# Input weighting and joined tables moved to GpSimd, with the front of an eight-core kernel reordered

## The edit

GpSimd takes the scaling of the joined tables from ScalarE, and the four products of inputs and weights from VectorE. TensorE adds the input products between column means 3 and 5, and the joined products after them, ahead of batch 0. ScalarE takes Tanh and a Sin on one element (which brings the table load) before it waits for the turns; the scaled rotation tables and the copies of column sums move too. The PSUM banks of the batches go from order 0, 1, 6 to 1, 6, 0, late column means start at batch 0, and the statistics of the last block lose a step.

```diff
@@ -47,10 +47,10 @@
 EPS = 1e-5
 SCALING = 32 / RK
 LATE_BANK = 5
-LATE_BATCHES = {1: (0,), 2: (1,), 3: (2,)}
-LATE_PLACED = (3,)
-
-LATE_AHEAD, LATE_BEHIND, LATE_LAST = (4, 5), (6,), (7,)
+LATE_BATCHES = {0: (0,), 1: (1,), 2: (2,), 3: (3,)}
+LATE_PLACED = (4,)
+
+LATE_AHEAD, LATE_BEHIND, LATE_LAST = (5,), (6,), (7,)
 WO, LB = A, A + 1
 LAST_PAIR0 = (NL - 1) * C + 4
 
@@ -65,7 +65,7 @@
 NB = H // BLOCK
 
 
-ROTATED = (0, 1, 6)
+ROTATED = (1, 6, 0)
 JOINED = 5
 WEIGHTED = 3
 WMEAN = 3
@@ -467,13 +467,30 @@
                 b = STATISTICS[i]
                 tt(rsk[:, 3, b], rsk[:, 2, b], powers[:, 0, b], ALU.pow).then_inc(s_krs, 1)
 
+            pool.wait_ge(s_low, 1)
+            for n in ON_TENSOR:
+                m = min(n, H - 1 - n)
+                first = turn_t[:, :, :, 1:1 + m]
+                for at, part in ((0, cos_t), (2, sin_t)):
+                    ins = tt(tmp_s[:, at:at + 2, :, 0:m], first,
+                             part[:, :, n:n + 1].unsqueeze(1).broadcast_to([P, 2, NL, m]), ALU.mult)
+                ins.then_inc(s_parts, 1)
+
             g.dma_start(lbh[:], lora_b).then_inc(w_hi_l, 16)
+
+            pool.wait_ge(s_x, 32)
+            pool.wait_ge(s_weight, 1)
+            wide_w = [x.unsqueeze(2).broadcast_to([P, H, C]) for x in (w_re, w_im)]
+            for part, (straight, crossed) in enumerate(((x1s, x2s), (x2s, x1s))):
+                tt(xw[:, part], straight[:], wide_w[0], ALU.mult).then_inc(s_xt, 1)
+                tt(xt[:, part], crossed[:], wide_w[1], ALU.mult).then_inc(s_xt, 1)
 
 
             pool.wait_ge(s_seed, 2)
             g.memset(fine_d[:, :, 1, :, 0:NEAR], 0.0).then_inc(s_none, 1)
 
             pool.wait_ge(s_seed, 4)
+            pool.wait_ge(s_xw, 1)
             g.dma_start(woh[:], wout_t).then_inc(w_hi_o, 16)
             for i in range(BATCHES - 1):
                 pool.wait_ge(s_dq, 4 * (i + 1))
@@ -556,6 +573,11 @@
             a(na, par[:, A_IM], ACT.Square).then_inc(s_ea, 1)
             act.wait_ge(s_ea, 2)
             a(mod, a_, ACT.Square).then_inc(s_ea, 1)
+            act.wait_ge(s_tab, 1)
+            a(cols[:, 6], cols[:, 2], ACT.Tanh).then_inc(s_tanh, 1)
+
+            act.wait_ge(s_const, 1)
+            a(warm[:], over_l[:, 0:1], ACT.Sin)
             act.wait_ge(s_vecs, 16)
             act.wait_ge(s_turns, 1)
             for j in range(NEAR):
@@ -571,9 +593,6 @@
             ins.then_inc(s_mult, 1)
             act.wait_ge(s_wmean, 1)
             a(wmean[:], psum[:, WMEAN, 0:D], ACT.Copy, scale=-float(L)).then_inc(s_wneg, 1)
-            act.wait_ge(s_tab, 1)
-            a(cols[:, 6], cols[:, 2], ACT.Tanh).then_inc(s_tanh, 1)
-
             a(sh, turns, ACT.Sin, scale=TWO_PI / 2)
             a(sn, turns, ACT.Sin, scale=vec(SIG)).then_inc(s_half, 1)
 
@@ -605,20 +624,6 @@
             act.wait_ge(s_seed, 1)
             for s in range(DB):
                 copied(s)
-            act.wait_ge(w_sum, 1)
-            a(wsum[:, 0:AR], psum[:, 7, 0:AR], ACT.Copy, scale=float(L))
-            a(wsum[:, EARLY_COLUMNS], psum[:, 0, :], ACT.Copy, scale=float(L)).then_inc(w_sums, 1)
-
-            def parts(i):
-
-                n = ON_TENSOR[i]
-                m = min(n, H - 1 - n)
-                for l in range(NL):
-                    for at, part in ((0, cos_t), (2, sin_t)):
-                        ins = a(tmp_s[:, at:at + 2, l, 0:m], turn_t[:, :, l, 1:1 + m], ACT.Copy,
-                                scale=part[:, l, n:n + 1])
-                ins.then_inc(s_parts, 1)
-
             def joined_out(i):
 
                 n = ON_TENSOR[i]
@@ -629,9 +634,15 @@
                       "p x (l m) -> p x l m", l=NL), ACT.Copy).then_inc(s_turned, 1)
                 act.wait_ge(s_turned, i + 1)
 
-            act.wait_ge(s_low, 1)
-            parts(0)
             a(warm[:], over_l[:, 0:1], ACT.Silu)
+            joined_out(0)
+            for l in range(NL):
+                ins = a(scaled_t[:, :, l], turn_t[:, :, l], ACT.Copy, scale=vec(SCL + l))
+            ins.then_inc(s_scaled, 1)
+            act.wait_ge(w_sum, 1)
+            a(wsum[:, 0:AR], psum[:, 7, 0:AR], ACT.Copy, scale=float(L))
+            a(wsum[:, EARLY_COLUMNS], psum[:, 0, :], ACT.Copy, scale=float(L)).then_inc(w_sums, 1)
+
 
             def negate_square(i):
 
@@ -652,8 +663,6 @@
                         dst, src = evicted(s, side, half)
                         ins = a(dst, src, ACT.Copy)
                 ins.then_inc(s_ev, 1)
-                if s == 0:
-                    joined_out(0)
                 if 4 <= s < 12:
                     negate_square(s - 4)
             def negate(k, first, end):
@@ -664,10 +673,6 @@
                 act.wait_ge(w_late, k + 1)
                 a(wbl[:, k, n], wbh[:, k, n].bitcast(F32), ACT.Copy, scale=-1.0).then_inc(w_neg, end - first)
 
-            act.wait_ge(s_turned, len(ON_TENSOR))
-            for l in range(NL):
-                ins = a(scaled_t[:, :, l], turn_t[:, :, l], ACT.Copy, scale=vec(SCL + l))
-            ins.then_inc(s_scaled, 1)
 
             act.wait_ge(s_wcat[0], 16)
             act.wait_ge(s_evd, 1)
@@ -886,14 +891,6 @@
             dve.wait_ge(s_mag, 3)
             seeded(0, tab_d[:, :, 0, :, 1:], mag_n[:, 0, :, 1:])
 
-            dve.wait_ge(s_weight, 1)
-            dve.wait_ge(s_x, 32)
-            wide_w = [x.unsqueeze(2).broadcast_to([P, H, C]) for x in (w_re, w_im)]
-            tt(xw[:, 0], x1s[:], wide_w[0], ALU.mult)
-            tt(xt[:, 0], x2s[:], wide_w[1], ALU.mult)
-            tt(xw[:, 1], x2s[:], wide_w[0], ALU.mult)
-            tt(xt[:, 1], x1s[:], wide_w[1], ALU.mult).then_inc(s_xt, 1)
-
             seeded(1, tab_d[:, :, 1, :, 1:], mag_n[:, 1, :, 1:])
             for i, rows in enumerate(FAR_PARTS):
                 seeded(2 + i, far_d[:, :, rows.start + 1:rows.stop + 1], mag_f[:, rows])
@@ -930,8 +927,20 @@
                     ins = v.tensor_tensor_reduce(diagonal[:, j], psum[:, bank, at:at + C * BLOCK], ident[:], 1.0 / L, 0.0,
                                                  ALU.mult, ALU.add, rsk[:, 4, j:j + 1])
                 ins.then_inc(s_gram, 1)
+                if n == 1:
+                    dve.wait_ge(s_gram, i + 1)
+                    ts(rsk[:, 1, b], rsk[:, 4, b], EPS, None, ALU.add).then_inc(s_m2, 1)
                 dve.wait_ge(s_proj, b.stop)
                 bank, at = PROJECTED[b.start]
+                if n == 1:
+
+                    mean = psum[:, bank, at + D:at + D + 1]
+                    dve.wait_ge(s_m2, 2)
+                    stt(rsk[:, 2, b], mean, mean, rsk[:, 1, b], ALU.mult, ALU.subtract, reverse1=True).then_inc(s_kve, 1)
+                    ts(rsk[:, 0, b], mean, 1.0, None, ALU.mult).then_inc(s_cm, 1)
+                    dve.wait_ge(s_cm, i + 1)
+                    centred(b.start)
+                    return
                 ts(rsk[:, 0, b], psum[:, bank, at + D:at + D + (n - 1) * (D + 1) + 1:D + 1], 1.0, None,
                    ALU.mult).then_inc(s_cm, 1)
                 dve.wait_ge(s_cm, i + 1)
@@ -1218,27 +1227,13 @@
                     if j % 8 == 4:
                         ins.then_inc(s_rem, 1)
 
-            for k in range(A):
-                if k % 2 == 0:
-                    pe.wait_ge(s_wcat[k // 2], 16)
-                column_means([k], 7, slice(0, AR))
-                ins = column_means([k], 0, EARLY_COLUMNS)
-                if k == 1:
-                    remainders()
-            ins.then_inc(w_sum, 1)
-
-            def weighted_inputs():
-
-                pe.wait_ge(s_xt, 1)
-                for part, matrix in enumerate((ident, nident)):
-                    o = psum[:, WEIGHTED + part, :]
-                    mm(o, ident[:], xw[:, part].rearrange("p h c -> p (h c)"), start=True, stop=False)
-                    ins = mm(o, matrix[:], xt[:, part].rearrange("p h c -> p (h c)"), start=False, stop=True)
-                ins.then_inc(s_xw, 1)
-
-            pe.wait_ge(s_ident, 1)
-            pe.wait_ge(s_wneg, 1)
-            weighted_inputs()
+            def weighted_inputs(part):
+
+                o = psum[:, WEIGHTED + part, :]
+                pe.wait_ge(s_xt, 2 * part + 1)
+                mm(o, ident[:], xw[:, part].rearrange("p h c -> p (h c)"), start=True, stop=False)
+                pe.wait_ge(s_xt, 2 * part + 2)
+                return mm(o, (ident, nident)[part][:], xt[:, part].rearrange("p h c -> p (h c)"), start=False, stop=True)
 
             def joined(i):
 
@@ -1251,18 +1246,33 @@
                     ins = mm(o, matrix[:], tmp_s[:, second, :, 0:m], start=False, stop=True)
                 ins.then_inc(s_joined, 1)
 
+            for k in range(A):
+                if k % 2 == 0:
+                    pe.wait_ge(s_wcat[k // 2], 16)
+                column_means([k], 7, slice(0, AR))
+                ins = column_means([k], 0, EARLY_COLUMNS)
+                if k == 1:
+                    remainders()
+                if k == 3:
+                    pe.wait_ge(s_ident, 1)
```

(17 more changed lines are left out.)

## What the kernel has to compute

```python
# front: s4d kernel with heads H=128, states N=64, length L=1024; C is the input x
dtA = (-exp(inv_A_real) + 1j * A_imag) * exp(log_dt)
Cc = (B * C) * (exp(dtA) - 1.0) / A
V = exp(dtA[:, :, None] * arange(L))
h = 2.0 * einsum('chn,hnl->chl', Cc, V).real        # (32, 128, 1024)
# tower: layernorm, product with Win, 4 layers; each has a decaying complex convolution
#   p = tanh(r) * exp(1j * angle(phz)) and its powers p ** arange(128), then an FFN of 512
h = h + tower(layernorm(h))                           # out by Wout
# end: base = xf @ W_base.T, top-2 router over 8 experts, LoRA of rank 16
h = h + experts(layernorm(h))                         # needs the column sums of the weights
```

## The kernel as it stood

| | us |
|---|---|
| median of 3 runs | 212.76 |
| the profiled execution, its own time | 212.99 |
| its span on the slowest core | 211.2 |
| PE busy | 188.4 (89%) |
| DVE busy | 170.6 (81%) |
| ACT busy | 129.9 (62%) |
| POOL busy | 80.0 (38%) |
| joined products on TensorE, start to end | 43.30 to 46.96 |
| wait of TensorE for batch 0 | 3.7 |

### Its profile

One profiled execution on the slowest core, in us unless ns is written; L12 is line 12 of the kernel. 1 busy time (PEld: TensorE's weight loads), 2 busy tenths in 40 slices (PEclk: granted clock), 3 DMA queues, 4 the chain that ended last, 5 costly groups with the idle time before them and its releaser, 6 DMA issues.

```text
span 211.2 us, 4465 instructions; the slowest of 8 cores (209.0 to 211.2 us)
## 1 busy us (share of the span) xinstructions
PE 188.4 (89%) x1532; PEld 156.2 (74%) x1532; DVE 170.6 (81%) x501; ACT 129.9 (62%) x361; POOL 80.0 (38%) x150
## 2 busy tenths in 40 slices
PE   0348999399999999769999999989999999999993
PEld 0333454176899898338988889878899899899893
DVE  3999999888999957599999999739779766656434
ACT  4979999347999979569888898852632112101000
POOL 5889100353554525447786646410300200300200
PEclk9995899759999999999999999999999999999999
DMA  4999993300000006997999250760141522232412
GB/s 87 286 313 323 291 301 131 102 0 0 3 3 3 5 0 181 281 307 123 167 196 192 18 98 0 116 101 13 12 92 49 107 46 99 24 75 104 70 29 99
DMA packets 8166, 23.47 MB, mean 111 GB/s; under 512 B 848, under 2 KB 3792, under 8 KB 7248
## 3 DMA queue, kind: packets, MB, share of 16 engines
q0 software_dynamic: 2736, 12.51, 29.1%
q1 hardware_dynamic: 5408, 10.69, 16.1%
HBM read 21.10 MB, written 2.10 MB: 110 GB/s over the span
## 4 chain that ended last, share of the span: by engine, by line
PE 72%; DVE 13%; ACT 9%; issue 2%; POOL 1%; DMA 1%; DVEq 0%
PE psum L1438 8%; PE psum L1439 8%; PE psum L1437 8%; PE psum L1359 8%; PE psum L1366 7%; ACT kt L653 6%; PE psum L1204 6%; PE psum L1275 5%; PE psum L1216 2%; PE psum L1290 2%; PE psum L1217 2%; PE psum L1299 2%; PE psum L1475 2%; PE psum L1346 1%; DVE ex L779 1%
## 5 line engine op out<-in xcount | busy, mean ns | idle before, releaser
L1437 PE MATMUL psum<-wbh,xh 128*128 128x324 f32 (+3 forms) x96 | 33.4, 348 | 0.0
L1438 PE MATMUL psum<-wbl,xh 128*128 128x324 f32 (+3 forms) x96 | 32.7, 341 | 0.0
L1439 PE MATMUL psum<-wbh,xl 128*128 128x324 f32 (+3 forms) x96 | 32.7, 340 | 0.0
L653 ACT ACTIVATE kt<-psum 64x128 f32<-64x128 f32 x62 | 24.2, 390 | 2.1 <-PE psum L1275 1.2
L480 POOL TENSOR_TENSOR much_d<-much_d 128x480 f32<-128x480 f32 x15 | 18.1, 1210 | 18.9 <-DVE fine_d L335 18.9
L1275 PEld LDWEIGHTS psum<-much_d,fine_d 128*64 128x64 f32 x512 | 17.0, 143 | 8.8 <-POOL much_d L480 4.5
L1275 PE MATMUL psum<-much_d,fine_d 128*64 128x64 f32 x512 | 19.3, 231 | 3.7 <-POOL much_d L480 3.7
L332 DVE TENSOR_TENSOR much_d<-psum,far_d 128x512 f32<-128x512 f32 (+1 forms) x32 | 19.9, 662 | 2.0 <-PE psum L1275 1.2
L1204 PE MATMUL psum<-wraw,over_l 128*128 128x512 f32 (+1 forms) x48 | 18.7, 526 | 2.6 <-DMA wraw<-wcat_t 2.6
L1366 PE MATMUL psum<-w,hid 128*128 128x128 f32 x128 | 20.0, 288 | 0.0
L518 POOL TENSOR_TENSOR rs<-ve,powers 128x1 f32<-128x1 f32 x32 | 17.3, 551 | 6.5 <-ACT ve L681 6.4
(11 more groups left out here) (254 smaller groups left out, 445.3 us busy)
## 6 DMA issues: line engine op xcount, KB each, us to landing
wraw<-wcat_t SPq DMA_DIRECT2D x4, 1160.0 KB, 15.7
wbl<-wcat_t POOLq DMA_DIRECT2D x8, 580.0 KB, 6.7
wbh<-wcat_t POOLq DMA_DIRECT2D x3, 1160.0 KB, 11.7
w<-w_t SPq DMA_DIRECT2D x2, 1024.0 KB, 25.0
h<-bbase_in POOLq DMA_DIRECT2D x4, 512.0 KB, 5.5
out<-h SPq DMA_DIRECT2D x6, 162.0 KB, 2.6
out<-h SPq DMA_DIRECT2D x4, 188.0 KB, 2.0
winm<-win_t SPq DMA_DIRECT2D x1, 512.0 KB, 6.3
```

Source lines behind the costliest of these rows:

```text
L653: ins = a(dst, src, ACT.Copy)
L1437: mm(dst, xh[:, u, k, :], wbh[:, k, o:o + n], start=(k == 0), stop=False)
L1438: mm(dst, xh[:, u, k, :], wbl[:, k, o:o + n], start=False, stop=False)
L1439: return mm(dst, xl[:, u, k, :], wbh[:, k, o:o + n], start=False, stop=(bank == 4 and k == A - 1))
```

## Measured

The kernel now needs 1.2% more time.

The kernel after took 215.19 us (median of 4 runs, 214.99 to 215.94) against 212.81 us: a ratio of 1.0121, 95% interval 1.0092 to 1.0151, so 2.4 us slower. The first four experiments ran in a later session, in which the kernel before took 212.56 us (median of 14), and their times are set against that; the last two ran on another chip. Some executions had a die at a lower clock and took longer: one each with the inputs back and with both back, left out of the ratios, and all of the last two experiments (cores 0 to 3, for the kernel before too), of which cores 4 to 7 alone are compared.

A forecast was written before the change was run, and what follows sets the result against it. The prediction took the front to be bound by VectorE. Batch 0 5.4 us later, plus 0.5 at batch 3, minus 1.2 for the old stall and 0.3 for the last block: 4.4 us slower, 217.2 us, range 211.8 to 219.2 us.

The forecast's parts named there:

- Main cause: Front, ahead of batch 0: GpSimd and VectorE take turns on two-input SBUF work; batch 0 starts 5.4 us later.
- The rival: Front: the engines overlap, batch 0 starts near 35 us with TensorE warm, kernel takes 208.7 us; chance of faster 0.22.
- the input products: Among the table scalings: four GpSimd products of 512 columns, about 1.25 us each, 5.1 us in all, delay batch 0.
- the joined tables ahead of the weights: Ahead of the weights: two GpSimd products of 504 columns make VectorE's weights chain end 2.5 us later, at 28.9 us.
- the start before: Start of batch 0 on VectorE in the old kernel: 37.67 us, against about 43.1 us forecast after.
- TensorE holds VectorE up by 0.5 us at batch 3: Batch 3: remaining joined products and three chunks of column means on TensorE may hold VectorE up, 0.5 us slower.
- VectorE's old stall a few batches behind batch 0: Early batches: the stall of the old order goes away, giving back about 1.2 us.
- the tidier last block: Last block: its tidier form gives back 0.3 us.
- the useful side: Front: input products off VectorE, a table load saved on ScalarE, joined products earlier; alone worth 3 to 4 us.

The follow-up runs named there:

- The first four experiments: Against the kernel after: input products back on VectorE, 213.59 us; joined tables back on ScalarE, 215.04 us; both back, 211.70 us; VectorE waiting for GpSimd's input products, 216.93 us.
- the last two: Column means of chunk 4 back at the tower's start, against the kernel after (219.52 us) and against both moves back (215.08 us); kernel before 216.28 us.

## Looking back

### Why the prediction was right in direction, and too high in size

The forecast was 217.2 us, 4.4 us slower; measured were 215.19 us, 2.4 us slower. The forecast let batch 0 of VectorE start 5.4 us later and lose 0.5 us more behind it; it started 3.9 us later on the median core, and nothing was lost behind it.

**Main cause, as forecast.** GpSimd and VectorE don't run side by side when both read two operands from SBUF, the on-chip memory. With the input products on GpSimd each took 2.7 to 3.1 us among VectorE's table scalings, and 1.08 us when VectorE was made to wait; each scaling behind the first took about 0.9 us longer. Work that VectorE did in 0.68 us was replaced by about 0.9 us in which VectorE is kept out. Batch 0 started at 40.7 us instead of 36.8 us on the median core. With the input products back on VectorE alone the kernel took 213.59 us, 1.0 us more than the 212.56 us of the old kernel in that session; with the joined-table products back on ScalarE as well, 211.70 us, 0.9 us less than the old one.

The Trainium skill says the same in "SBUF — State Buffer", section "Who interferes with whom": a VectorE instruction with two SBUF inputs contends with a GpSimd instruction that reads SBUF, and the later one waits for the whole of the other. The traces agree: a scaling of 2.02 us grew to 2.92 us.

**The rival, that the engines overlap and the kernel takes 208.7 us, fell.** The rows of the changed kernel show the engines taking turns, and when VectorE stood still until GpSimd was done, batch 0 began at the same 40.7 us.

**Step mis-sized: the input products.** The forecast took 1.25 us for each, read off a batch sum of 480 columns (1.21 us), 5.1 us in all, and 0.9 us for TensorE behind them. Measured on core 3: from the first scaling at 27.62 us to the end of the last product at 39.35 us are 11.7 us, less 8.2 us of scalings, 3.5 us. A product that has been let in behind a scaling needs about 0.9 us more, not 1.25. TensorE's addition took 1.2 us. With the 2.4 us that VectorE no longer spends, these make the 2.3 us by which batch 0 moves behind the weights.

The Trainium skill, "GPSIMD Engine Reference", section "Instruction dispatch", puts an instruction with two inputs at about 2.5 cycles an element; as an estimate, at the 1.2 GHz of the page's example, 512 elements make 1.07 us. The run in which VectorE waits agrees: 1.08 us.

**Step mis-sized: the joined tables ahead of the weights.** The forecast let VectorE lose 2.5 us there to GpSimd's two products. Measured: the first scaling starts at 27.7 us on the median core after the change, at 26.1 us before it and at 26.2 us with both pieces of work back, so the loss is 1.5 to 1.6 us. On core 3 VectorE lost 0.7 us in one product (1.81 us for 1.09) and 0.8 us in the next small instruction (1.06 us for 0.28); the first of the two GpSimd products had begun 0.55 us ahead of VectorE's.

**Step mis-sized: the start before.** The forecast began its sum from batch 0 at 37.67 us, on the slowest core, which was 0.9 us behind the median of 36.8 us. After the change no core was behind by that much (40.57 to 40.92 us).

**Step that failed: TensorE holds VectorE up by 0.5 us at batch 3.** It did not: VectorE's batches followed each other without a gap, as the joined products ran at full clock (0.59 us for two) ahead of batch 0. Where they ran at half clock (0.84 us a pair, on one core of the kernel with the joined tables back on ScalarE), such a stall did come, of 1.20 us.

**Steps that held.** VectorE's old stall a few batches behind batch 0 and the tidier last block were to give back 1.2 and 0.3 us; on the median core the stretch from batch 0 to the end of the last batch on TensorE became 1.3 us shorter, and the one from there to the tower's first statistics 0.2 us (47.5 us became 46.1 us in all). A further 0.3 us of the measured difference lies outside the span: the time exceeded the slowest core's span by 1.8 us before and by 2.1 us after (also in the run where VectorE waits), for which no run gives a cause.

**Worth of the rest.** The forecast put the useful side at 3 to 4 us, the relief of VectorE in it. With both moves taken back it was 0.9 us in time. Batch 0 then starts at 36.8 us as before: VectorE's chain sets it, so the table load of 1.28 us saved on ScalarE buys nothing. What remains is the missing stall and the tidier last block (1.6 us up to the tower's first statistics) and 0.2 us in the tower, 1.8 us on the median core; about half of that is lost again on the slowest core.

### What to carry to other kernels

Before moving work from VectorE to GpSimd, look at what VectorE does in that stretch: if its instructions have two SBUF inputs, the move adds GpSimd's time to VectorE's chain instead of taking VectorE's away, and here only work beside instructions with an input in PSUM, as the batch sums, ran at its own speed (480 columns, 1.21 us). A single input on VectorE's side is not always a safeguard: in the old kernel a GpSimd product of 64 columns took 0.85 us beside a TENSOR_SCALAR with one large input and ended just behind it, where one of 128 columns took 0.46 us beside a RECIPROCAL. The traces of the old kernel show it already: look for a short instruction of one engine that ends just behind a long one of the other, as here.

```profile
16.26 0.68 DVE L782 TENSOR_SCALAR tab_d<-turn_n 128x1024 f32<-128x1024 f32 x1
16.26 0.85 POOL L455 TENSOR_TENSOR turn_t<-tmp_s 128x64 f32<-128x64 f32 x1
```

For a kernel whose time is that of the slowest of eight cores, compare medians over cores stage by stage as well, as the gain on a typical core (1.3 us with the joined tables back) can vanish in one core's clock.

### What the hardware showed that was not expected

- VectorE and GpSimd, both with work queued that reads two operands from SBUF, alternated strictly, one instruction each: neither was starved in 11.7 us of four scalings and four products.
- A wait of TensorE was followed by slower work. With VectorE waiting for the inputs, batch 0 began 5.05 us after TensorE had run out of work, and its 32 matmuls took 1.97 us, the next column means 2.08 us, batch 1 1.72 us; usual are 1.15, 1.12 and 1.15 us. The granted clock was 0.57 to 0.79 between 42 and 50 us on the eight cores. As VectorE sets the pace there, the median core lost only 0.2 us by it up to the tower.
- The same program with the same light TensorE work fell to half clock at 93 us on core 3 and not on core 6: the 1.9 us of tower that it costs, on one core of eight, set the time of that execution.
